# Attention and feed-forward block on eight cores: the second modulation network moved from TensorE to GpSimd and ScalarE, the maxima of four heads instead of seven ahead of the blocks, the last rotation behind them, and stacked rows written two apart

## The chip, the cores and the metric

One Trainium2 chip, all 8 cores. Each core computes one of the 8 batch elements, a sequence of 512 tokens with 512 features, and exchanges nothing with the others. The metric is the device time of the slowest core in microseconds (us), as the median of several runs.

## The reference

Cut to what matters; `c` is the condition vector of 512 numbers of a batch element.

```python
x = rmsnorm(x) * (1 + scale0) + shift0            # scale0, shift0: ternary projection of c
h1 = silu(c @ t1_w1 + t1_b1);  s1, b1 = split(h1 @ t1_w2 + t1_b2)
nx = rms(x) * w_norm1 * (1 + s1) + b1
q, k, v = nx @ wq + bq, nx @ wk + bk, nx @ wv + bv          # 16 heads of 32
q, k = q * cos + rotate_half(q) * sin, k * cos + rotate_half(k) * sin
x = x + softmax(q @ k.T / sqrt(32)) @ v @ wo + bo
h2 = silu(c @ t2_w1 + t2_b1);  s2, b2 = split(h2 @ t2_w2 + t2_b2)   # 512x512, then 512x1024
nx = rms(x) * w_norm2 * (1 + s2) + b2
x = x + (gelu(nx @ w_gate) * (nx @ w_up)) @ w_down          # 2048 hidden features
```

The kernel keeps every factor of a large product as a high and a low half-precision part and multiplies high by high, high by low and low by high.

## The kernel before

Features lie on the 128 partitions, tokens along the free axis, so a 512x512 array is four tiles of 128x512. The code is written by hand for each engine, in order, with semaphores; nothing reorders it. What an engine does next is what stands next in its program, and SP's DMA queue is issued in order too. SP issues all the DMAs.

The order of the work: ternary projection and first norm; first small network t1; second norm; projections of keys and queries in four pairs (`PAIRS_KQ`: keys of heads 0 to 7, queries of heads 0 to 7, then both of heads 8 to 15), each of two PSUM tiles in the two "ring" banks. A pair then goes: ScalarE adds the bias (`rope_bias`, L731), VectorE makes the rotation (`rotation_products`, `rotate`, L1048 to L1059), ScalarE rounds the result to its high part (`rope_high`, L739), VectorE subtracts to get the low part (`rotated_low`, L1066), and SP stacks high and low parts by DMA into the areas `kS` and `qS`, six DMAs a pair (L331). In these areas each head has its key or query three times in 96 rows (high, low, high, and high, high, low), so that one matmul with 96 rows makes the three partial products. A DMA takes 128 partitions (16 features of 8 heads) and writes 16 rows with 8 heads of 512 tokens each.

The softmax needs the maximum of each row of scores before the exponentials. So each head's scores are made twice: once with the queries on the output's partitions, for the maximum (`scores("max", ...)` L507; VectorE reduces in `head_max` L1071), and once transposed, for the probabilities (L509), where 32 more rows (96 to 127 of `kS` and `qS`) subtract the maximum. Those rows hold negated maxima: for four heads at once GpSimd negates and splits them (`negated_maxima`, L384 to L389), TensorE transposes (`transpose_maxima`, L523), ScalarE copies them into `mrow` (L777), and SP writes `mrow` into `qS` (`maxima`, L335), 32 rows in one DMA. Its place in SP's program is behind all 24 stacking DMAs.

`AFTER_QK` is the hand-written order between the projections and the blocks: the maxima of the first `LEAD` = 7 heads, the projection of v in halves (`project_v`), four tasks of the second small network t2 (`t2_layer`), and the first transpose. Then come 16 blocks (`for b in range(H)`). Block b makes four tiles of probabilities' scores (two heads, half of their rows, `block_probs`) with the four maximum tiles of head b + 7 between them as long as there are any, and then the product of the probabilities of block b - 1 with v (`probs_v`, L539). ScalarE takes the exponentials (L791) and, in every even block, copies two heads' results out of PSUM (`copy_pv`, L798); VectorE turns the sums of the same. Every fourth block starts with a wait for its row of maxima (`mrow_in`). Six PSUM banks ("pair") go round among all the tiles of scores, so that a score waits for the reduction or the exponential of the tile six before it. The output projection stands in the last blocks and behind them, then the feed-forward part.

The network t2 before: its first layer is 16 matmuls of one column and its second eight tasks of four such matmuls, three in `AFTER_QK` and five behind the products of blocks 0 to 4 (`T2_STEP`), with `silu` on VectorE between them and a ScalarE copy of one column behind each (`t2_part`, L770). The low parts of the output projection's weights are made on VectorE between the rotations (`low(3, ...)`, L1002).

## Time and profile before

| what | us |
|---|---|
| median of 3 runs (329.96, 330.07, 349.23) | 330.07 |
| the profiled execution, its own time | 307.04 |
| its span on the slowest core (cores 302.6 to 304.9) | 304.9 |
| TensorE busy / VectorE / ScalarE / GpSimd | 275.5 / 181.5 / 142.5 / 12.4 |
| projections of keys and queries begin, end | 43.4, 67.4 |
| from there to block 0 | 67.4 to 94.4 |
| blocks 0 and 1 | 94.4 to 102.8 |
| blocks 2 to 9 | 102.8 to 137.6 |
| blocks 10 to 15, output projection, its norm's start | 137.6 to 171.9 |
| feed-forward part | 171.9 to 304.9 |

The profile shows one execution of the slowest core. An operation's duration contains its latency: TensorE's matmuls of 512 columns show 0.38 us each but start 0.22 us apart, and VectorE's show 0.69 and start 0.61 apart, so costs are taken from starts. Idle time before a group and its releaser stand in square brackets. The chain that ended last is 72% TensorE, 11% VectorE, 7% DMA and 5% ScalarE.

### The profile page before, as it was taken

The numbers are of one execution on the slowest core, as the hardware profiler recorded it, in microseconds if no ns is written. First come the engines' busy times: TensorE is split into PE (matmuls) and PEld (weight loads), VectorE is DVE, ScalarE is ACT, GpSimd is POOL, SyncE is SP. The second block draws the span as 40 slices with busy tenths as digits, with TensorE's granted clock in tenths as the row PEclk, the third lists the DMA queues.
The fourth block names the chain that finished last, engine by engine and source line by source line (L and its number), as shares of the span: only waits on it lengthen the run. The fifth ranks groups of instructions, "written<-read, shape, count | busy, mean of one in ns | idle before, by whom it ended". The sixth has DMA issues, their size and how long they took to land.

```text
span 304.8 us, 3806 instructions; the slowest of 8 cores (302.6 to 304.9 us)
## 1 busy us (share of the span) xinstructions
PE 275.5 (90%) x1420; PEld 134.5 (44%) x1420; DVE 181.5 (60%) x284; ACT 142.5 (47%) x226; POOL 12.4 (4%) x26
## 2 busy tenths in 40 slices
PE   0379959999999998999998898999999999999995
PEld 0279933446445443222323453444444444444442
DVE  0195979897999578862427769973525343431113
ACT  1624756543416475768877715651515151421110
POOL 0002100000000002010100020000000000000000
PEclk9999999998799999999999899999999999999999
DMA  3999998199920050004904132196000000000003
GB/s 103 340 342 337 333 312 249 34 121 121 121 32 9 19 206 0 19 0 117 313 3 156 52 110 97 25 335 260 4 1 0 0 2 0 0 2 0 0 0 138
DMA packets 8272, 32.86 MB, mean 108 GB/s; under 512 B 1184, under 2 KB 4896, under 8 KB 6176
## 3 DMA queue, kind: packets, MB, share of 16 engines
q1 hardware_dynamic: 8256, 32.64, 38.0%
q8 instruction: 11, 0.18, 0.3%
q14 instruction: 5, 0.04, 0.1%
HBM read 27.92 MB, written 1.05 MB: 95 GB/s over the span
## 4 chain that ended last, share of the span: by engine, by line
PE 72%; DVE 11%; DMA 7%; ACT 5%; issue 2%; SPq 2%; POOL 0%; DVEq 0%; ACTq 0%; POOLq 0%
PE ring L417 19%; PE pair L652 13%; PE pair L417 12%; PE ring L539 9%; DVE mx L1071 4%; DMA mods_w<-in_t 4%; PE pair L425 3%; PE pair L509 3%; PE pair L507 3%; DMA attn_area<-qhl 2%; PE pair L549 2%; PE pair L609 2%; PE pair L458 2%; PE ring L609 2%; ACT osb L798 1%
## 5 line engine op out<-in xcount | busy, mean ns | idle before, releaser
L1071 DVE TENSOR_REDUCE mx<-pair 128x1 f32<-128x512 f32 x64 | 39.4, 682 | 7.5 <-PE pair L507 7.2
L652 PE MATMUL pair<-hT,attn_area 128*128 128x512 f16 x192 | 43.6, 379 | 0.0
L417 PE MATMUL pair<-nx,attn_area 128*128 128x512 f16 x168 | 38.1, 379 | 1.0 <-DVE nx L1017 0.5
L417 PE MATMUL ring<-nx,attn_area 128*128 128x512 f16 x168 | 37.4, 379 | 0.0
L791 ACT ACTIVATE probs<-pair 128x512 f32<-128x512 f32 x64 | 33.1, 603 | 2.8 <-PE pair L509 2.5
L539 PE MATMUL ring<-probs,v 128*64 128x512 f32 x128 | 31.0, 604 | 2.1 <-ACT osb L798 2.0
L652 PEld LDWEIGHTS pair<-hT,attn_area 128*128 128x128 f16 x192 | 18.8, 98 | 22.7
L417 PE MATMUL ring<-nx,wqkvo 128*128 128x512 f16 x96 | 24.0, 416 | 3.3 <-DVE nx L1015 3.1
L417 PEld LDWEIGHTS pair<-nx,attn_area 128*128 128x128 f16 x168 | 16.0, 98 | 22.0 <-DVE nx L1017 2.9
L872 ACT CAST hT<-qb 128x512 f16<-128x512 f32 x16 | 9.9, 618 | 33.4 <-DVE qb L1223 32.0
L417 PEld LDWEIGHTS ring<-nx,attn_area 128*128 128x128 f16 x168 | 16.4, 98 | 19.8
L507 PE MATMUL pair<-attn_area 96*128 96x512 f16 x64 | 23.1, 409 | 1.5 <-DVE mx L1071 0.8
L1123 DVE SCALAR_TENSOR_TENSOR attn_area<-mods_w,attn_area 128x1024 f16<-128x1024 f32 x12 | 14.5, 1222 | 14.3 <-ACT attn_area L815 14.3
L509 PE MATMUL pair<-attn_area 128*128 128x512 f16 x64 | 21.0, 381 | 0.5 <-ACT probs L791 0.5
L1103 DVE STREAM_TRANSPOSE y<-ring 32x512 f32<-32x512 f32 x16 | 11.4, 712 | 12.6 <-PE ring L539 12.4
L417 PEld LDWEIGHTS ring<-nx,wqkvo 128*128 128x128 f16 x96 | 10.0, 106 | 17.1 <-DVE nx L1015 3.7
L815 ACT ACTIVATE attn_area<-mods_w 128x1024 f16<-128x1024 f32 x12 | 12.3, 1058 | 10.7 <-PE ring L417 10.6
L1231 DVE TENSOR_TENSOR hT<-qb,hT 128x512 f16<-128x512 f32 x16 | 11.0, 692 | 9.6 <-ACT hT L872 9.6
L539 PEld LDWEIGHTS ring<-probs,v 128*64 128x64 f32 x128 | 8.0, 136 | 17.3 <-issue 13.9
L464 PE MATMUL pair<-absum,ones 128*128 128x1 f32 x8 | 2.3, 358 | 12.9 <-ACT v L681 12.9
L1223 DVE TENSOR_TENSOR qb<-pair,qb 128x512 f32<-128x512 f32 x7 | 4.8, 690 | 15.1 <-PE pair L417 15.1
L798 ACT COPY osb<-ring 32x512 f32<-32x512 f32 x16 | 9.2, 576 | 7.8 <-PE ring L539 7.6
(141 smaller groups left out, 349.7 us busy)
## 6 DMA issues: line engine op xcount, KB each, us to landing
mods_w<-in_gud SPq DMA_DIRECT2D x4, 1536.0 KB, 9.2
mods_w<-in_t SPq DMA_DIRECT2D x1, 3072.0 KB, 15.1
attn_area<-qhl SPq DMA_DIRECT2D x24, 128.0 KB, 6.9
stage<-in_gud SPq DMA_DIRECT2D x2, 1536.0 KB, 7.7
probs<-in_gud SPq DMA_DIRECT2D x2, 1536.0 KB, 8.2
probs<-in_w_proj SPq DMA_DIRECT2D x4, 512.0 KB, 9.2
mods_w<-in_t SPq DMA_DIRECT2D x1, 2048.0 KB, 19.1
attn_area<-in_wqkvo SPq DMA_DIRECT2D x2, 1024.0 KB, 23.8
```

The lines of the kernel that those rows point to most:

```text
L417: mm = nc.tensor.matmul(ps, lhs(p, k), rhs(q, k), start=(k == 0 and p + q == 0), stop=(k == KT - 1 and (p, q) == PARTS[-1]))
L507: mm = nc.tensor.matmul(bank[n], qS[0:96, h, t * P:(t + 1) * P], kS[0:96, h, :], start=True, stop=True)
L509: mm = nc.tensor.matmul(bank[n], kS[:, h, t * P:(t + 1) * P], qS[:, h, :], start=True, stop=True)
L539: mm = nc.tensor.matmul(ring[0][at:at + 2 * HD, :], v[:, k, i, HD * (h % 2):HD * (h % 2 + 2)], probs[:, slot(h, k), :], start=(k == 0), st ...
L609: mm = nc.tensor.matmul(gu_bank[n], wgu[:, 0, p, c, k, f * P:(f + 1) * P], ux[:, q, k, :], start=(k == 0 and p + q == 0), stop=(k == KT - ...
L652: mm = nc.tensor.matmul(bank[m], wdn[:, f // GF % 4, p, f % GF, m * P:(m + 1) * P], hT[:, q, f % 3, :], start=(f == 0 and p + q == 0), sto ...
L791: nc.scalar.activation(probs[:, slot(h, k), :], bank[n], ACT.Exp, scale=1.0 / SQRT_HD).then_inc(bank_free[n], 1)
L798: nc.scalar.copy(osb[at:at + HD, h // HT, :], ring[0][3 * HD * c:3 * HD * c + HD, :]).then_inc(o_copied, 1)
L815: nc.scalar.activation(dst[0], src, ACT.Copy, scale=W_SCALE).then_inc(g_hi, 1)
L1071: nc.vector.tensor_reduce(mx[:, h, t:t + 1], bank[n], AX_X, ALU.max).then_inc(bank_free[n], 1)
L1103: nc.vector.transpose(den_turned[at:at + HD, :], ring[0][HD * (c + 1):HD * (c + 2), :]).then_inc(den_turn, 1)
L1123: nc.vector.scalar_tensor_tensor(out=dst[1], in0=src, scalar=W_SCALE, in1=dst[0], op0=ALU.mult, op1=ALU.subtract).then_inc(g_lo, 1)
```

## The change

- The network t2 leaves TensorE. Its weights are laid out transposed in memory; GpSimd multiplies each 128x512 slice by the condition vector (`t2_multiply`, 4 slices), ScalarE sums along the row with its accumulator (`t2_sum`), GpSimd computes the silu (with a power of -1), TensorE spreads the result over 128 rows in four small matmuls (`z_row`, behind the scores of block 0), ScalarE copies that, GpSimd multiplies 8 more slices and ScalarE sums one in each of blocks 2 to 9. VectorE adds the bias at the end.
- Ahead of the blocks stand the maxima of `INIT` = 4 heads. Blocks 0 and 1 carry two heads of maxima each, blocks 2 to 9 one (`MAX_STEP`). The transposes of the later rows of maxima are at the end of blocks 2, 6 and 10 instead of 1, 5 and 9.
- On VectorE the last pair's `rotate` and `rotated_low` stand behind the 16 maxima; on ScalarE the last `rope_high` stands behind the first row of maxima, and half of the additions to `xT` stand further back.
- The low parts of the output projection's weights are made on GpSimd from a buffer of their own, whose DMA no longer waits.
- The stacking DMAs write every second row of 32 instead of 16 neighbouring rows.

```diff
-LEAD = 7
+INIT = 4
-    uses += [use[0:2] for use in AFTER_QK if use[0] in ("mt", "t2") or use[0] == "v" and use[2] == 0]
+    uses += [use[0:2] for use in AFTER_QK if use[0] == "mt" or use[0] == "v" and use[2] == 0]
...
+AFTER_QK = [("max", 0, 0), ("max", 0, 1), ("v", 0, 0), ("v", 0, 1), ("max", 1, 0), ("v", 1, 0), ("max", 1, 1), ("v", 1, 1),
+            ("max", 2, 0), ("v", 2, 0), ("max", 2, 1), ("v", 2, 1), ("max", 3, 0), ("max", 3, 1), ("v", 3, 0), ("mt", 0), ("v", 3, 1)]
+MAX_STEP = {0: (4, 5), 1: (6, 7), **{b: (b + 6,) for b in range(2, H - 6)}}
+MT_STEP = {g: HT * g - 2 for g in range(1, KT)}
+Z_STEP = 0
+T2_ACC = {b: b - 2 for b in range(2, 2 * KT + 2)}
...
-                            at = block_row * HD + c * (HD // 2)
-                            sp.dma_start(dst[at:at + HD // 2, r * HP:(r + 1) * HP, :], qhl[:, n % 2, c, part, :]).then_inc(stacked[n], 16)
+                            at = block_row * HD + c
+                            sp.dma_start(dst[at:at + HD - 1:2, r * HP:(r + 1) * HP, :], qhl[:, n % 2, c, part, :]).then_inc(stacked[n], 16)
...
+            def t2_multiply(n):
+                nc.gpsimd.tensor_tensor(mods_w[:, n, :], mods_w[:, n, :], cond_all[:, :], ALU.mult).then_inc(t2_product, 1)
+
+            def output_weights_low(k):
+                src = stage_qkvo[3][:, k * D:(k + 1) * D]
+                nc.gpsimd.tensor_scalar(src, src, W_SCALE, None, ALU.mult).then_inc(o_scaled, 1)
+                pool.wait_ge(o_scaled, k + 1)
+                nc.gpsimd.tensor_tensor(wqkvo[:, 3, 1, k, :], src, wqkvo[:, 3, 0, k, :], ALU.subtract).then_inc(o_lo, 1)
+
+            pool.wait_ge(t2_in, 16)
+            pool.wait_ge(q_lo, 6)
+            for n in range(KT):
+                t2_multiply(n)
             negated_maxima(0)
+            pool.wait_ge(t2_dot, KT)
...
+            nc.gpsimd.tensor_tensor(ez[:, 1, :], ez[:, 1, :], minus[:, :], ALU.pow).then_inc(z2_step, 1)
...
+            pool.wait_ge(*ring_read("zrow", 0))
+            t2_multiply(KT)
+            t2_multiply(KT + 1)
             negated_maxima(1)
-            for g in range(2, KT):
-                negated_maxima(g)
-                divide(g - 2)
+            for n in range(KT + 2, 3 * KT):
+                t2_multiply(n)
+            pool.wait_ge(w_hi, 4)
+            output_weights_low(0)
+            output_weights_low(1)
+            divide(0)
+            negated_maxima(2)
...
+            def z_row():
+                ps, filled = ring_turn("zrow", 0)
+                pe.wait_ge(z2_step, 4)
+                for k in range(KT):
+                    mm = nc.tensor.matmul(ps[:, k * P:(k + 1) * P], z[:, 1, k:k + 1].to_broadcast([P, P]), ident32[:, :], start=True, stop=True)
...
+            def t2_sum(n):
+                act.wait_ge(t2_product, n + 1)
+                total = z[:, 1, n:n + 1] if n < KT else y[:, 1, n - KT:n - KT + 1]
+                nc.scalar.activation(mods_w[:, n, :], mods_w[:, n, :], ACT.Identity, accum_out=total).then_inc(t2_dot, 1)
...
+                if b in T2_ACC:
+                    t2_sum(KT + T2_ACC[b])
...
-            for n in range(4):
-                if 0 < n <= HALF_PAIRS:
+            for n in range(3):
+                if n:
                     rotated_low(n - 1)
                 rotation_products(n)
...
+            rotation_products(3)
+            rotated_low(2)
+            for h in range(INIT):
+                for t in range(TT):
+                    head_max(h, t)
+            rotate(3)
             rotated_low(3)
```

TensorE between the projections and block 0. `ring<-nx,wqkvo` are the projections of keys and queries, `ring<-wqkvo,nx` those of v, `pair<-attn_area` scores (L507 and L545 for maxima, L509 and L547 for probabilities), `mods_w` the network t2. Before:

```order
L417 MATMUL ring<-nx,wqkvo 128x512 x96
L417 MATMUL ring<-wqkvo,nx 128x512 x12
L425 MATMUL ring<-vecs,mods_w 128x1 x16
L507 MATMUL pair<-attn_area 128x512 x6
L417 MATMUL ring<-wqkvo,nx 128x512 x6
L507 MATMUL pair<-attn_area 128x512 x2
L417 MATMUL ring<-wqkvo,nx 128x512 x6
L507 MATMUL pair<-attn_area 128x512 x4
L425 MATMUL ring<-z,mods_w 128x1 x4
```

And now, the whole of it up to block 0:

```order
L458 MATMUL ring<-nx,wqkvo 128x512 x96
L545 MATMUL pair<-attn_area 128x512 x4
L458 MATMUL ring<-wqkvo,nx 128x512 x12
L545 MATMUL pair<-attn_area 128x512 x2
L458 MATMUL ring<-wqkvo,nx 128x512 x6
L545 MATMUL pair<-attn_area 128x512 x2
...
L545 MATMUL pair<-attn_area 128x512 x4
L458 MATMUL ring<-wqkvo,nx 128x512 x6
L561 MATMUL ring<-ident,nm 32x128 x4
L458 MATMUL ring<-wqkvo,nx 128x512 x6
L547 MATMUL pair<-attn_area 128x512
```

The first score now stands ahead of v's first product, t2 is gone, and 16 tiles of maxima stand ahead of the first tile of probabilities instead of 28.

ScalarE up to block 0, as it stands now:

```order
L785 CAST qhl<-y 128x512 x2
L790 ACTIVATE v<-ring 128x8x2x32
L796 ACTIVATE xT<-xT,shift_bo 128x512 x2
L737 ACTIVATE mods_w,z<-mods_w 128x512 x2
L790 ACTIVATE v<-ring 128x8x2x32
L737 ACTIVATE mods_w,z<-mods_w 128x512 x2
L790 ACTIVATE v<-ring 128x8x2x32
L796 ACTIVATE xT<-xT,shift_bo 128x512 x2
L803 COPY mrow<-ring 32x512
L827 ACTIVATE ez<-z 128x4
L785 CAST qhl<-y 128x512 x2
L790 ACTIVATE v<-ring 128x8x2x32
```

The last pair's rounding (the second `CAST qhl<-y`) stands behind the copy of the first row of maxima; before, only v's first copy stood between it and the cast of pair 2. SP still issues that pair's six DMAs ahead of the row's.

ScalarE in the blocks. Before, blocks 4 to 6 (`osb` are the copies of two heads' results, `nx` the output of a group of four heads):

```order
L791 ACTIVATE probs<-pair 128x512 x4
L798 COPY osb<-ring 32x512 x2
L770 ACTIVATE y<-ring,vecs 128x1
L791 ACTIVATE probs<-pair 128x512 x4
L802 ACTIVATE nx<-osb,vecs 128x512
L777 COPY mrow<-ring 32x512
L791 ACTIVATE probs<-pair 128x512 x4
```

And now, blocks 5 to 7:

```order
L835 ACTIVATE probs<-pair 128x512 x4
L846 ACTIVATE nx<-osb,vecs 128x512
L737 ACTIVATE mods_w,y<-mods_w 128x512
L835 ACTIVATE probs<-pair 128x512 x4
L842 COPY osb<-ring 32x512 x2
L737 ACTIVATE mods_w,y<-mods_w 128x512
L803 COPY mrow<-ring 32x512
L835 ACTIVATE probs<-pair 128x512 x4
```

A sum of 512 columns stands in each of blocks 2 to 9, and the copy of a row of maxima stands between an even block's copies and the next block's exponentials, where it stood behind an odd block before.

## Rows read from the trace of the kernel before

**Rows 1.** Busy time by stretch: us, busy (instructions) of each engine, PEclk, DMA share, GB/s
```profile
94.40:102.80 8.40, 7.97 (x45) 3.90 (x43) 6.09 (x11) 4.73 (x11) 0.69 (x3) 1.00 0.01 2
102.80:137.60 34.80, 32.88 (x159) 12.19 (x157) 25.92 (x43) 23.57 (x46) 3.83 (x8) 1.00 0.16 53
```

**Rows 2.** Timeline of TensorE: start, us, line, operation, count [idle before <-releaser]
```profile
43.37 24.16 PE L417 MATMUL ring<-nx,wqkvo 128*128 128x512 f16 x96 [3.13 <-DVE nx L1015]
67.37 2.75 PE L417 MATMUL ring<-wqkvo,nx 128*128 128x512 f16 x12
69.96 3.78 PE L425 MATMUL ring<-vecs,mods_w 128*128 128x1 f32 x32
74.59 2.72 PE L507 MATMUL pair<-attn_area 96*128 96x512 f16 x6 [0.85 <-DMA attn_area<-qhl]
...
82.48 0.95 PE L425 MATMUL ring<-z,mods_w 128*128 128x1 f32 x8
...
94.41 0.38 PE L509 MATMUL pair<-attn_area 128*128 128x512 f16 x1
```

**Rows 3.** Timeline of VectorE and ScalarE around the last rotation
```profile
75.53 1.29 DVE L1066 TENSOR_TENSOR qhl<-y,qhl 128x512 f16<-128x512 f32 x2 [1.79 <-ACT qhl L739]
...
79.34 13.37 DVE L1071 TENSOR_REDUCE mx<-pair 128x1 f32<-128x512 f32 x22
...
74.83 1.14 ACT L739 CAST qhl<-y 128x512 f16<-128x512 f32 x2 [4.07 <-DMA attn_area<-qhl]
```

**Rows 4.** Timeline of GpSimd and ScalarE: the first row of maxima
```profile
87.89 0.27 POOL L384 TENSOR_SCALAR nmf<-mx 128x16 f32<-128x16 f32 x1 [49.84 <-DVE mx L1071]
...
89.37 0.58 ACT L777 COPY mrow<-ring 32x512 f16<-32x512 f16 x1 [0.94 <-PE ring L523]
```

**Rows 5.** Stacking: SP's timeline (58 to 67), its landing times, a stretch
```profile
58.49 8.80 SPq L331 DMA_DIRECT2D attn_area<-qhl  x12
...
DMA to landing us min/median/max: 3.5/7.2/9.7
...
66.00:68.00 2.00, 2.00 (x11) 0.88 (x9) 1.91 (x3) 0.43 (x1) 0.00 (x0) 1.00 1.14 113
```

**Rows 6.** The DMA of a row of maxima: 89 to 94 us in 40 slices, landing
```profile
GB/s 0 0 0 0 0 0 0 0 0 0 0 0 0 0 0 0 0 25 188 172 164 172 180 123 25 0 0 0 0 0 0 0 0 0 0 0 0 0 0 0
...
DMA to landing us min/median/max: 2.4/2.5/2.6
```

**Rows 7.** Stretches of 2 us, columns as in Rows 1: TensorE's granted clock
```profile
42.00:44.00 2.00, 0.63 (x2) 0.28 (x3) 1.34 (x2) 1.92 (x3) 0.00 (x0) 1.00 1.10 356
...
74.00:76.00 2.00, 1.41 (x4) 0.59 (x5) 0.47 (x1) 1.14 (x2) 0.00 (x0) 0.50 1.11 123
...
80.00:82.00 2.00, 2.00 (x10) 0.89 (x9) 2.00 (x5) 0.37 (x2) 0.00 (x0) 0.97 1.15 113
```

**Rows 8.** Timeline of TensorE and ScalarE in two blocks without t2
```profile
123.61 1.94 PE L539 MATMUL ring<-probs,v 128*64 128x512 f32 x8
...
127.45 0.39 PE L509 MATMUL pair<-attn_area 128*128 128x512 f16 x1 [0.49 <-ACT probs L791]
...
131.86 1.94 PE L539 MATMUL ring<-probs,v 128*64 128x512 f32 x8
...
125.59 1.18 ACT L798 COPY osb<-ring 32x512 f32<-32x512 f32 x2 [1.11 <-PE ring L539]
```

**Rows 9.** Prices: ScalarE, GpSimd, and VectorE beside a power on GpSimd
```profile
77.65 2.54 ACT L764 ACTIVATE xT<-xT,shift_bo 128x512 f32<-128x512 f32 x4
...
L681 ACT ACTIVATION_READ_ACCUMULATOR v<-probs 128x1 f32 x4 | 0.7, 186 | 0.0
...
L395 POOL TENSOR_TENSOR osb<-osb,y 128x512 f32<-128x512 f32 x3 | 3.8, 1270 | 16.5 <-DVE y L1112 16.5
...
36.67 1.38 POOL L373 TENSOR_TENSOR inv<-ssq,half 128x4 f32<-128x4 f32 x1 [8.82 <-DVE ssq L925]
...
36.50 2.49 DVE L1002 SCALAR_TENSOR_TENSOR wqkvo<-attn_area,wqkvo 128x512 f16<-128x512 f32 x4
```

More of the change, by code:

```diff
@@ L118, in block_probs, with block_max @@
     return [(2 * (b // 2) + c, 2 * (b % 2) + k) for k in range(2) for c in range(2)]
+def block_max(b, t):
+    units = [(h, q) for h in MAX_STEP.get(b, ()) for q in range(TT)]
+    n = len(units) // TT
+    return units[t * n:(t + 1) * n]
 def bank_uses():
-    uses = [("max", h, t) for h in range(LEAD) for t in range(TT)]
+    uses = [("max", h, t) for h in range(INIT) for t in range(TT)]
     for b in range(H):
@@ L1125, in _ @@
             for b in range(H):
[L1126 to L1128 removed]
+                for t in range(TT):
+                    for head, q in block_max(b, t):
+                        head_max(head, q)
                 if b in PV_STEP:
```

154 lines of the change are left out of this document (70 added, 84 removed).

## The prediction

> **What bounds the kernel now.** I read the busy time by stretches first: up to the end of the projections of keys and queries (67.4 us) and behind the attention (171.9 us) nothing of weight is changed, so the question lies in the 104.5 us between. Then TensorE's own order there [rows 2]: v's first product starts at 67.37, t2's first layer follows at 69.96, the first score for a maximum starts only at 74.59, after a wait for the stacking DMAs, and block 0 starts at 94.41. Between 77.7 and 94.4 the bound is VectorE: 22 maxima in a row take 13.37, 0.61 us each. It starts on them late, because the last rotation stands ahead of them, and its low part waits 1.79 for ScalarE's rounding, which had waited 4.07 for the same DMAs [rows 3]. From 102.8 to 137.6 TensorE is the bound (32.88 busy of 34.8), ScalarE has 23.57 and VectorE 25.92 [rows 1]. The reader is to see three engines with loads of 68 to 94% there, so that work moved from one to another isn't free by itself.
>
> **The stacking.** Twelve DMAs (query and key parts of heads 0 to 7) are issued from 58.49 on and move 12 x 0.131 = 1.57 MB at 113 GB/s with all 16 DMA engines busy [rows 5]: 13.9 us. The quickest landing, 3.5, less its own 1.2 of transfer leaves 2.3 of latency. 58.5 + 13.9 + 2.3 = 74.7, which is the 74.59 of [rows 2]: the start of the maxima is set by the rate of these DMAs. They write 16 neighbouring rows each. The DMA of the row of maxima writes 32 rows and runs at 164 to 188 GB/s [rows 6]. The change spreads each DMA over every second of 32 rows. No row shows that pattern; its ends are 113 (no gain) and 211 GB/s, which is one DMA of 0.131 MB per 0.62 us of issue. I take 175, since the 32 rows are the nearest. The roundings of pair 1 can be issued from about 63.5, its 0.79 MB take 4.5, latency 2.3: the maxima can start at **70.3** instead of 74.6. The Trainium skill (SBUF — State Buffer, Door 1: The DMA port swizzle) says that bits 4 to 2 of the row number pick the port, so 16 neighbouring rows reach 4 ports and a step of two over 32 rows reaches 8, and it gives 104 and 189 GB/s. By 189 this step would be 0.3 us earlier; that the step of two works like the full 32 rows no row here shows.
>
> **From there to block 0.** TensorE now has ahead of the last four maxima 12 score and 36 v matmuls, 48 x 0.216 = 10.4 (0.216 is a twelfth of the 2.59 from v's first matmul to the layer behind it [rows 2]), and waits twice some 0.4 for ScalarE to empty v's only PSUM bank: 81.5. VectorE's own 16 x 0.61 = 9.8 from 72 on would be done at 81.8, so it's TensorE that feeds it: last maximum at 81.5 + 0.4 + 4 x 0.61 = **84.3**. t2's first layer (3.8) and three of its second (1.0 each) are gone from TensorE here [rows 2]; in their place GpSimd does four products of 1.27 [rows 9] from 72 to 78, where it stood idle, and ScalarE four sums between its copies of v, where it waits for TensorE anyway. They cost nothing. Then a chain that was hidden before comes into the open. Negation, transpose and copy of the row of maxima take 89.95 - 87.89 = 2.1 [rows 4]: 86.4. Only then ScalarE rounds the last rotated pair (two casts in 1.14 [rows 3], the first out after some 0.8 with a small exponential ahead of it): 87.3. SP issues that pair's six DMAs ahead of the row's DMA, since the row stands behind them in its queue. 0.79 + 0.13 MB at 175 take 5.2, latency 2.3: block 0 starts at **94.8**, against 94.41. **+0.4.** Before, the row's DMA had landed at 92.5 (89.95 and 2.5 [rows 4, 6]) with TensorE still at work on maxima; the three heads fewer that are done ahead (12 x 0.22 = 2.6 on TensorE, 7.3 on VectorE) buy nothing here, because the row's DMA is what ends last. Ends of this term: -1.2 (211 GB/s) and +7.6 (113 GB/s in both places).
>
> **Blocks 0 and 1.** Each now carries eight maxima: 16 x 0.61 = 9.8 on VectorE and 0.3 until the first comes, 10.1 against 8.4 [rows 1]: **+1.7.** TensorE's load without wait would be 24 x 0.216 + 1.0 + 1.9 = 8.1 (the last two are the row of the small network, priced as a t2 layer, and one product of probabilities and v).
>
> **TensorE's clock.** TensorE is done with v at about 87.2 and stands idle until 94.8, 7.6 us. An idle time of 3.1 us up to 43.4 left the granted clock at 1.00; from 70 on, small f32 matmuls and a short wait brought it to 0.50, that is 1.2 GHz, until 80.1, 5.5 us after load came back at 74.6 [rows 7]. So blocks 0 and 1 start at 1.2 GHz. If all of 5.5 us were TensorE's, that costs 2.7; if VectorE hides it, 0. VectorE is the bound in these two blocks with 2.0 to spare, so I take the middle: **+1.3.**
>
> **Blocks 2 to 9.** Before, 34.8: three of them carry a t2 layer of 1.0 on TensorE, and two blocks without one take 131.86 - 123.61 = 8.25. In such a pair ScalarE's two copies end at 126.77, and TensorE waits 0.49, until 127.45, for the exponential behind them to free a PSUM bank [rows 8]. That wait has no slack. The change puts a sum over 512 columns between copy and exponentials: 0.63 (four of such size in 2.54) and 0.19 to read the accumulator, 0.82 [rows 9]. The copy of the row of maxima, in blocks 5 and 9 before, moves to blocks 2, 6 and 10, right behind the sum: 0.58 more in two of four pairs. 4 x (8.25 + 0.82) + 2 x 0.58 = 37.4: **+2.6.** The sums of the odd blocks fall where ScalarE is ahead of TensorE and cost nothing; if that cover goes, 0.8 each, 3.2 in all. The gain of the removed t2 layers (3 x 1.0 on TensorE) is inside the 37.4. Ends: 33.0 (-1.8) if all sums hide, 40.6 (+5.8) if none does. GpSimd has six products, four scalings and subtractions of output weights and two divisions in this stretch. Of a scaling of 512 columns no row tells; between 0.27 (16 columns) and 1.27 (two inputs) I take 0.8, which makes 18 of 37 us, and by either end the first division waits 2 at most.
>
> **The last row of maxima.** It is transposed in block 10 instead of 9. Block 11 takes 2.9 on TensorE; copy 0.6, issue to landing 2.5 [rows 6] and four exponentials ahead of the copy some 0.7 beyond TensorE: 3.8 in all: **+0.9.** The weight loads behind it in SP's queue start some 3 us later; before, they had landed well ahead of their first reader. At nothing I cost the four low parts of the output weights that leave VectorE (0.6 each, three of them beside its waits for ScalarE, the last behind the rotation that now stands behind the maxima) and the wait that SP loses, behind DMAs that are still moving then.
>
> **Sum:** 0.4 + 1.7 + 1.3 + 2.6 + 0.9 = 6.9. The profiled execution took 307.04 with a span of 304.9; the sum would make it 313.9. The median of the runs shown is 330.07, 7% above it, with nothing in the trace to say where; 330.07 + 6.9 = **337.0.**
>
> **Rivals.**
> (a) Not slower: the sums hide in ScalarE's gaps and stacking runs at SP's issue rate. For: ScalarE idles 11.2 of 34.8. Against: the copy-to-exponential handover has no slack. Blocks 2 to 9 take 33.0, block 0 starts at 93.2, blocks 0 and 1 stay at +1.7, no clock loss: -1.8 - 1.2 + 1.7 = -1.3, **328.8**; with blocks at TensorE's bare load (32.88 less 3 x 1.0 = 30) 325.5 and below. It decides from the point where two blocks take under 8.4.
> (b) Stacking stays at 113 GB/s since the step of two gains nothing. Maxima start at 74.6 (+4.3), pair 3 and the row need 8.1 instead of 5.2 (+2.9): **344.2**. Against: [rows 6].
> (c) GpSimd and VectorE get in each other's way. The power on four numbers took 1.38 at 36.67 beside four VectorE instructions with two SBUF inputs each, and those kept 0.62 [rows 9]: VectorE wasn't held up. Here it would hold the last rotation's rounding behind the power, 1.4 on the chain to block 0: **338.4**.
> (d) The clock also falls in TensorE's idle 67.4 to 70.3. Then 5.5 us of the feeding of maxima run at 1.2 GHz: +2.7, **339.7**. Against: 3.1 idle at 43.4 without loss.
>
> **Chances.** Forecast 0.50, (a) 0.22, (b) 0.12, (c) 0.08, (d) 0.08. The range leaves out most of (a) below 330 and the upper half of (b): 330 to 344, with about 0.2 left out. 2% is about what can be told from no change here, 323.5 and 336.7 are its edges. The forecast lies on the upper edge, 337.0; half of its 0.50 goes to each side, 0.24 and 0.26. Slower: 0.24 + 0.12 + 0.06 + 0.06 = 0.48. Faster: 0.10 out of (a). Within: 0.42.
>
> **What would show it.** DMAs of pairs 0 and 1 landed and first score at about 70; stacking rows at 160 GB/s or more. TensorE idle for 7 us before block 0 with the row's DMA as its releaser, clock 0.50 behind it. Blocks 0 and 1 near 10 to 11.5. Waits of TensorE for the exponentials of 1.3 or more in every second block. A first wait at block 12. I am wrong if block 0 starts before 92, if blocks 2 to 9 take under 35, or if GpSimd's 512-column products take far over 1.3.

## The result, and the profile after

The changed kernel takes 335.71 us as the median of six runs (314.11 to 338.36), the kernel before in its six 329.88. In most executions of either kernel, the profiled one of the change among them (cores 6 and 7), two or more cores ran at a lower clock and longer, mostly by 7 to 8%, so the ratio is made from the executions without that: **1.021, 95% interval 1.017 to 1.026**, 314.1 against 307.5, 6.6 us more. Forecast were 337.0 and +6.9. The interval lies on both sides of 2%.

The readings below are of core 0 where no other core is named, and so are the comparisons with the kernel before: its core 0 spans 303.2, that of the change 310.1. The stretches of [rows 1] now:

```profile
94.40:102.80 8.40, 8.16 (x31) 3.78 (x31) 7.32 (x12) 4.55 (x8) 2.49 (x2) 0.72 0.00 0
102.80:137.60 34.80, 30.26 (x134) 9.48 (x134) 26.36 (x43) 24.63 (x51) 20.92 (x21) 1.00 0.20 53
```

In the first, TensorE's granted clock is 0.72 where it was 1.00; in the second TensorE has 30.3 us of work where it had 32.9 and stands idle for 4.5 where it was 1.9, and GpSimd has 20.9 where it had 3.8. Of the 25 matmuls fewer (134 against 159) 24 are those of t2, so the time is lost in waits and not in other work.

TensorE's timeline up to block 0, which answers to [rows 2]:

```profile
68.53 1.02 PE L545 MATMUL pair<-attn_area 96*128 96x512 f16 x4 [1.82 <-DMA attn_area<-qhl]
...
80.71 1.46 PE L458 MATMUL ring<-wqkvo,nx 128*128 128x512 f16 x6
84.47 0.38 PE L561 MATMUL ring<-ident,nm 128*32 128x128 f16 x4 [2.30 <-POOL nm L396]
84.79 2.17 PE L458 MATMUL ring<-wqkvo,nx 128*128 128x512 f16 x6
92.61 0.58 PE L547 MATMUL pair<-attn_area 128*128 128x512 f16 x1 [5.64 <-issue]
...
97.68 1.71 PE L481 MATMUL ring<-ident,z 128*128 128x128 f32 x8
```

The first score for a maximum stands at 68.5 where it stood at 73.3 on this core (74.6 in [rows 2], core 7), and block 0 still starts where it did: at 92.61, before at 92.86. SP shows what the 5.64 wait for: the last pair's six DMAs, and the row's DMA behind them. Below that stand three stretches with the clock in the third column from the right (the last two are DMA share and GB/s):

```profile
86.23 3.77 SPq L337 DMA_DIRECT2D attn_area<-qhl  x6
90.04 0.63 SPq L341 DMA_DIRECT2D attn_area<-mrow  x1
...
attn_area<-qhl SPq DMA_DIRECT2D x24, 128.0 KB, 2.4
```

```profile
66.00:68.00 2.00, 0.72 (x4) 0.10 (x2) 1.78 (x4) 1.25 (x3) 0.00 (x0) 1.00 0.71 195
...
88.00:90.00 2.00, 0.00 (x0) 0.00 (x0) 0.00 (x0) 0.00 (x0) 0.00 (x0) 0.50 0.73 199
96.00:98.00 2.00, 2.00 (x7) 1.07 (x6) 2.00 (x4) 0.98 (x2) 0.00 (x0) 0.50 0.00 0
```

The row's issue at 90.04 and the landing time of such a DMA, 2.5 [rows 6], give 92.5. The stacking DMAs land after 2.4 (last figure of its row) where they took 7.2, at 195 to 199 GB/s. TensorE, VectorE, ScalarE and GpSimd all stand idle from 88 to 90, the clock is at 0.50, and it's still there at 96 to 98 under full load.

In the blocks, TensorE in blocks 3 and 5, and at the start of block 12:

```profile
106.44 1.94 PE L577 MATMUL ring<-probs,v 128*64 128x512 f32 x8
...
111.63 0.39 PE L547 MATMUL pair<-attn_area 128*128 128x512 f16 x1 [1.51 <-ACT probs L835]
...
120.47 0.39 PE L547 MATMUL pair<-attn_area 128*128 128x512 f16 x1 [1.23 <-ACT probs L835]
121.14 0.39 PE L545 MATMUL pair<-attn_area 96*128 96x512 f16 x1 [0.28 <-DVE mx L1119]
...
149.34 1.04 PE L547 MATMUL pair<-attn_area 128*128 128x512 f16 x4 [0.82 <-DMA attn_area<-mrow]
```

And ScalarE's handover from block 2 to block 3:

```profile
108.42 1.18 ACT L842 COPY osb<-ring 32x512 f32<-32x512 f32 x2 [1.28 <-PE ring L577]
109.63 0.63 ACT L737 ACTIVATE mods_w<-mods_w 128x512 f32<-128x512 f32 x1
110.16 0.19 ACT L737 ACTIVATION_READ_ACCUMULATOR mods_w<-mods_w 128x1 f32 x1
110.37 0.58 ACT L803 COPY mrow<-ring 32x512 f16<-32x512 f16 x1
110.98 2.06 ACT L835 ACTIVATE probs<-pair 128x512 f32<-128x512 f32 x4
```

The wait of 0.49 of [rows 8] has become 1.51, and what lies between the copies and the exponentials is the sum and the row's copy.

Below, "product b" is the product of block b's probabilities with v; it stands at the end of block b + 1. The 6.9 us of core 0 come to: product 1 at 106.44 against 103.16, **+3.3**; from there to product 9 36.60 against 34.01, **+2.6**; from product 9 to product 11 7.27 against 6.50, **+0.8**, the wait at block 12; behind it nothing changes by more than 0.3.

The eight cores differ in one term. From block 0's start to product 1 cores 0, 4 and 5 take 13.6 to 13.8, the other five 12.5 to 12.6 (the kernel before 10.3 on all). On those five the clock is back sooner, as here on core 2, where core 0 still has 0.50:

```profile
96.00:98.00 2.00, 2.00 (x15) 1.48 (x14) 2.00 (x5) 1.07 (x3) 0.00 (x0) 1.00 0.00 0
```

### The profile page after: what moved, and what is told of

Its sections match the earlier page's. It is cut to its first block, busy times and chain, and to the rows that moved or that the text cites. A ratio compares the mean times of both kernels' runs of the same rounds, so it can differ in the third digit from the quotient of the medians.

```text
span 334.1 us, 3657 instructions; the slowest of 8 cores (308.5 to 334.1 us)
## 1 busy us (share of the span) xinstructions
PE 290.4 (87%) x1332; PEld 129.9 (39%) x1332; DVE 179.3 (54%) x277; ACT 149.4 (45%) x243; POOL 40.9 (12%) x51
## 4 chain that ended last, share of the span: by engine, by line
PE 62%; issue 13%; DVE 9%; DMA 8%; ACT 4%; SPq 3%; POOL 1%; POOLq 1%; DVEq 0%; ACTq 0%
PE ring L458 22%; PE pair L693 15%; PE pair L458 13%; PE ring L577 6%; DMA mods_w<-in_t 6%; DVE mx L1119 3%; PE pair L545 2%; PE pair L547 2%; DVE y L1141 1%; PE pair L496 1%; DVE attn_area L1011 1%; SPq L311 1%; ACT x2T L728 1%; SPq L337 1%; DMA attn_area<-mrow 1%
## 5 line engine op out<-in xcount | busy, mean ns | idle before, releaser
L693 PE MATMUL pair<-hT,attn_area 128*128 128x512 f16 x192 | 52.7, 436 | 0.0
L458 PE MATMUL pair<-nx,attn_area 128*128 128x512 f16 x168 | 45.5, 436 | 0.4 <-DVE nx L1065 0.4
L458 PE MATMUL ring<-nx,attn_area 128*128 128x512 f16 x168 | 45.3, 436 | 0.0
L547 PE MATMUL pair<-attn_area 128*128 128x512 f16 x64 | 22.3, 394 | 12.5 <-issue 6.2
L693 PEld LDWEIGHTS pair<-hT,attn_area 128*128 128x128 f16 x192 | 20.9, 109 | 29.5 <-issue 29.5
L458 PEld LDWEIGHTS pair<-nx,attn_area 128*128 128x128 f16 x168 | 17.9, 108 | 26.8 <-issue 24.7
L458 PEld LDWEIGHTS ring<-nx,attn_area 128*128 128x128 f16 x168 | 18.3, 109 | 25.8 <-issue 25.8
L545 PE MATMUL pair<-attn_area 96*128 96x512 f16 x64 | 22.9, 401 | 2.8 <-DMA attn_area<-qhl 1.8
L406 POOL TENSOR_TENSOR mods_w<-mods_w,cond_all 128x512 f32<-128x512 f32 x12 | 14.8, 1268 | 45.3 <-DVE qhl L1114 34.1
L859 ACT ACTIVATE attn_area<-mods_w 128x1024 f16<-128x1024 f32 x12 | 12.3, 1058 | 14.0 <-PE ring L458 14.0
L547 PEld LDWEIGHTS pair<-attn_area 128*128 128x128 f16 x64 | 5.9, 100 | 29.7 <-issue 14.2
```

Of the source, the lines that this page charges most:

```text
L406: nc.gpsimd.tensor_tensor(mods_w[:, n, :], mods_w[:, n, :], cond_all[:, :], ALU.mult).then_inc(t2_product, 1)
L458: mm = nc.tensor.matmul(ps, lhs(p, k), rhs(q, k), start=(k == 0 and p + q == 0), stop=(k == KT - 1 and (p, q) == PARTS[-1]))
L545: mm = nc.tensor.matmul(bank[n], qS[0:96, h, t * P:(t + 1) * P], kS[0:96, h, :], start=True, stop=True)
L547: mm = nc.tensor.matmul(bank[n], kS[:, h, t * P:(t + 1) * P], qS[:, h, :], start=True, stop=True)
L693: mm = nc.tensor.matmul(bank[m], wdn[:, f // GF % 4, p, f % GF, m * P:(m + 1) * P], hT[:, q, f % 3, :], start=(f == 0 and p + q == 0), sto ...
L859: nc.scalar.activation(dst[0], src, ACT.Copy, scale=W_SCALE).then_inc(g_hi, 1)
```

## The experiments

Each ratio is to the kernel before on the same chips, with its 95% interval; the change itself stands at 1.0214.

**1. Stacking into 16 neighbouring rows.** The changed kernel, with

```diff
-                            at = block_row * HD + c
-                            sp.dma_start(dst[at:at + HD - 1:2, ...
+                            at = block_row * HD + c * (HD // 2)
+                            sp.dma_start(dst[at:at + HD // 2, ...
```

> The changed kernel, with the stacking DMAs back on 16 neighbouring rows. Theory of the prediction (the rate of these DMAs sets the start of the maxima, and once more, with the last pair in front of the row's DMA, the start of block 0): maxima start at 74.6 instead of 68.5, block 0 some 8 us later than in the changed kernel, a ratio to the kernel before of 1.045 to 1.055. Rival (the DMAs are hidden by the rotations on VectorE, the row's DMA by its latency): under 2 us later, ratio under 1.03.

Measured: 324.53, ratio 1.053 (1.049 to 1.057), the theory's range. TensorE's timeline on its core 2, and the landing time on its page:

```profile
72.68 1.86 PE L545 MATMUL pair<-attn_area 96*128 96x512 f16 x4 [6.76 <-DMA attn_area<-qhl]
...
101.97 0.58 PE L547 MATMUL pair<-attn_area 128*128 128x512 f16 x1 [8.13 <-issue]
```

```profile
attn_area<-qhl SPq DMA_DIRECT2D x24, 128.0 KB, 5.7
```

The step of two is worth 3.2% within the change. On core 2 the maxima start at 72.7 where the change has 68.6, 4 us later, and block 0 at 102.0 where it has 92.6, another 5 for the last pair with the row. Without it the new order would have cost 16 us.

**2. The step of two alone, in the kernel before.** The same two lines the other way round.

> The kernel before, with every stacking DMA on every second row of 32, and nothing else changed. Theory: VectorE's last rotation no longer waits for the stacking of pair 1 (4.07 us of ScalarE's wait go), the maxima start 2.5 to 3 us earlier, and as VectorE bounds the stretch up to block 0, 1.5 to 2.5 us are left at the end: ratio 0.992 to 0.996. Rival (the gain is lost again in TensorE at 1.2 GHz or at block 5): 0.998 to 1.002.

Measured: 307.07, ratio 0.998 (0.995 to 1.001), a miss. The figure is the rival's, but not for the rival's reason: most of the gain wasn't lost later, it never arose. The DMAs land as fast as in the change, but VectorE's maxima start only 0.8 sooner (75.32 against 76.10), because they stand behind the last rotation in its own queue, and block 0 starts at 92.08 instead of 92.86. ScalarE's wait for the DMAs [rows 3] was mostly not what held the maxima. One side effect shows in the stretch in which the clock was 0.50 before [rows 7]:

```profile
74.00:76.00 2.00, 1.12 (x6) 0.29 (x3) 1.85 (x5) 0.79 (x3) 0.00 (x0) 1.00 0.73 205
```

**3. The row of maxima ahead of the last pair on SP.** The changed kernel, with

```diff
             for n, (m, r) in enumerate(PAIRS_KQ):
+                if n == 3:
+                    maxima(0)
...
-            maxima(0)
             maxima(1)
```

> The changed kernel, with the DMA of the first row of maxima issued ahead of the six DMAs of the last pair. Theory: block 0 waits for this DMA alone, which stood behind 3.7 us of issues and a cast; block 0 starts 4 to 4.7 us earlier, and as blocks 0 and 1 stay bound by VectorE the whole is kept: ratio 1.005 to 1.009. TensorE's idle time ahead of block 0 falls from 6 to 2 us, so that its clock stays up, which gives up to 1.3 more. Rival (something else comes due just behind, as the last pair's stacking for head 8 in block 2): under 2 us, ratio over 1.015.

Measured: 311.45, ratio 1.0085 (1.005 to 1.012); the theory holds. Core 0:

```profile
87.78 0.38 PE L548 MATMUL pair<-attn_area 128*128 128x512 f16 x1 [0.55 <-issue]
```

Block 0 starts 4.8 us sooner than in the change, and this core's span, 303.1, is that of the kernel before. The slowest core is 5 us longer, though (308.4): on six of the eight, product 4 and product 8 each ran at the low clock (3.2 to 3.6 us instead of 1.94), and product 9 came 3.3 us later behind product 1 than on the two others (39.9 against 36.6).

**4. Two sums in each odd block, none in the even ones.** The changed kernel, with

```diff
-T2_ACC = {b: b - 2 for b in range(2, 2 * KT + 2)}
+T2_ACC = {b: (b - 3, b - 2) for b in range(3, 2 * KT + 2, 2)}
```

> The changed kernel, with the sums of blocks 2, 4, 6 and 8 moved to blocks 3, 5, 7 and 9, two in each. Theory of the prediction (a sum between copy and exponentials costs its whole 0.82 us, one behind an odd block's exponentials costs nothing): 3.3 us less than the changed kernel, ratio 1.010 to 1.012. Rival (ScalarE has no slack in the odd blocks either, so two sums there take back most): 0 to 1.5 us less, ratio 1.016 to 1.021.

Measured: 312.39, ratio 1.014 (1.010 to 1.018), between the two. From product 1 to product 9 35.10 instead of 36.60. By pairs of blocks (product 1 to 3, 3 to 5, 5 to 7, 7 to 9) the change takes 9.45, 9.29, 9.44, 8.42 and this kernel 8.69, 9.30, 8.70, 8.41: the first and third win 0.75, the others nothing.

**5. No sums in the blocks.** `T2_ACC = {}`; the modulation of the second norm is set to zero, and VectorE waits for GpSimd's last product where it waited for the last sum.

> The changed kernel without ScalarE's eight row sums in blocks 2 to 9: the modulation of the second norm is left at zero, so the output isn't the reference's; GpSimd's products stay. Between the product of block 1 and that of block 9 the changed kernel needs 40.1 us on an undisturbed core, the kernel before 37.3, and the changed one with two sums each in the odd blocks 38.9. The prediction's step has 0.82 in each of four pairs of blocks, 3.3 in all (36.9, ratio 1.010). Rival, from the run with the sums in the odd blocks: in pairs 4/5 and 8/9 VectorE (inversion of the sums of the probabilities ahead of the maxima) ends as late as ScalarE, so that only pairs 2/3 and 6/7 win 0.8 each and the other two 0.2 at most (38.3, ratio 1.014 to 1.016).

The three figures in that text run to product 10 (on core 0 they are 40.1, 37.7 and 38.6), not to product 9; to product 9 they are 36.6, 34.0 and 35.1. Measured: 312.01, ratio 1.014 (1.008 to 1.020), the rival's. To product 9 it takes 35.1 on the five cores whose clock stayed at 1.00 there, by pairs 8.70, 9.30, 8.69, 8.42, the same as with all eight sums in odd blocks. So the sums cost 1.5 us, not 3.3, and where they stand in odd blocks they cost nothing. What bounds the second pair is VectorE, here in the changed kernel from block 4 to block 5:

```profile
117.87 1.46 DVE L1141 STREAM_TRANSPOSE y<-ring 32x512 f32<-32x512 f32 x2 [0.71 <-PE ring L577]
119.36 0.25 DVE L1146 RECIPROCAL rden<-y 128x16 f32<-128x16 f32 x1
119.65 0.71 DVE L1150 STREAM_TRANSPOSE y<-rden 128x512 f32<-128x512 f32 x1
120.39 2.48 DVE L1119 TENSOR_REDUCE mx<-pair 128x1 f32<-128x512 f32 x4
```

Turning and inverting the sums of the probabilities (2.5 us) stand ahead of the four maxima, and the first of these must free its bank for the block's last score. It is at 121.0 and TensorE at 121.14, whatever ScalarE does. The same row of work stands in blocks 8 and 9, where TensorE's last wait for VectorE ends at 139.88.

**6. TensorE kept at work ahead of block 0.** The changed kernel, with

```diff
+            for _ in range(24):
+                nc.tensor.matmul(bank[n], qS[0:96, 0, 0:P], kS[0:96, 0, :], start=True, stop=True)
             for b in range(H):
```

> The changed kernel, with 24 more matmuls of 512 columns on TensorE between v's last product and block 0, where it stood idle; their results go to a bank that the first scores overwrite. 24 x 0.216 = 5.2 us, from the time on at which that bank is free (about 86.5), so block 0 starts no later than 92.6 as before. It prices the clock alone. Theory: with the clock at 1.00 in blocks 0 and 1 they are VectorE's 16 maxima and what stands before, and the product of block 1 comes 1.0 to 1.6 us sooner (128.. in the changed kernel's core 0: from 106.44 to about 105.1); ratio to the kernel before 1.016 to 1.018. Rival 1: VectorE hides the low clock, nothing is won (1.020 to 1.023). Rival 2: the later falls of the clock in blocks 5 and 9 on some cores hang on the state in which block 0 is reached; then they go too and the slowest core wins 4 us more (1.004 to 1.009).

Measured: 312.13, ratio 1.015 (1.009 to 1.021). Core 0, timeline and one stretch:

```profile
86.95 6.55 PE L610 MATMUL pair<-attn_area 96*128 96x512 f16 x24
93.34 0.38 PE L548 MATMUL pair<-attn_area 128*128 128x512 f16 x1
```

```profile
96.00:98.00 2.00, 1.79 (x12) 1.33 (x13) 2.00 (x4) 0.73 (x2) 0.00 (x0) 1.00 0.00 0
```

The extra matmuls began at the low clock and so took 6.55 and put block 0 off by 0.7. Even so product 1 comes at 105.34 instead of 106.44. From block 0's start to product 1 it's 12.0 us, and that on all eight cores, where the change takes 13.8: **1.8 us is the price of the low clock on this core**. On cores 4 and 5 of the change it is 1.6, on the other five 0.5 to 0.6. Three cores still had a product at the low clock in blocks 5 or 9, so rival 2 falls: those falls don't hang on how block 0 is reached.

**7. Edits 3 and 4 together.**

> The changed kernel with both earlier edits: the row's DMA ahead of the last pair's six on SP, and two sums each in blocks 3, 5, 7 and 9. Measured apart they took 1.0085 and 1.0138 against 1.0214 for the change alone. If the two gains add up (4.0 and 2.3 us): 307.8, ratio 0.999 to 1.003. If the falls of the clock in blocks 5 and 9 take them back: 1.005 to 1.009.

Measured: 307.95, ratio 1.001 (0.998 to 1.005). The gains add up (4.0 and 2.3 us apart, 6.2 together), although seven of the eight cores had one product at the low clock, 1.65 us on the path of each (36.75 against 35.10 to product 9).

**8. Seven heads of maxima ahead again.** The changed kernel with `INIT = 7`, one head of maxima in each of blocks 0 to 8, the later transposes in blocks 1, 5 and 9.

> The changed kernel with seven heads of maxima ahead of the blocks again (one head in each of blocks 0 to 8, transposes at the end of blocks 1, 5 and 9), the last rotation between the maxima of heads 3 and 4 and its low part behind head 4's. It prices the number of heads ahead alone. Theory (the row's DMA ends last in any case, so the number of heads ahead changes nothing up to block 0): block 0 at 92 to 94, but TensorE has 12 maxima more to do in its idle time, so the clock stays up, blocks 0 and 1 take 8.4 instead of 10.1, and the last row's wait at block 12 goes: 1.3 + 1.7 + 0.9 = 3.9 less than the change, ratio 1.008 to 1.011. Rival, from the run that had the row's DMA first and two sums in odd blocks besides, and came out at 1.0058 with the clock low behind block 0's start all the same: VectorE's row of 28 maxima and the rotation ends last, block 0 at 93.5 or later at 1.2 GHz, 1.014 to 1.019.

Measured: 310.22, ratio 1.009 (1.006 to 1.012), the theory's range, but by a partly different way. The wait at block 12 is gone, and from block 0's start to product 1 it takes 10.9 to 11.7; but block 0 starts later than in the change, behind the row's DMA, and the clock did fall (mean 0.54, 0.64 and 0.50 from 96 to 100 on cores 0, 1 and 6):

```profile
93.84 0.58 PE L548 MATMUL pair<-attn_area 128*128 128x512 f16 x1 [1.67 <-DMA attn_area<-mrow]
...
141.44 0.38 PE L562 MATMUL ring<-ident,nm 128*32 128x128 f16 x4 [1.39 <-POOL nm L397]
```

The second line stands at the end of block 9. Block 9 carries no maxima here, and from product 7 to product 8 it takes 3.55, in the kernel before 3.54 and in the change 5.58. But the last row's transpose, which stands there again, now waits 1.39 for GpSimd: its program has the division of the second group, which needs VectorE's inverted sums, ahead of the last negation, where the kernel before had it behind.

**9. The same with edits 3 and 4.**

> As the run with the row's DMA first and two sums in each odd block, and seven heads of maxima ahead of the blocks as in the kernel before (one head in each of blocks 0 to 8, the transposes in blocks 1, 5 and 9; the last rotation behind the maxima of five heads' first four). TensorE is at work until block 0, so the clock stays at 1.00. Theory: block 0 at about 93 to 94 (VectorE's 28 maxima from 70 on: 70 + 17.1 + rotation 2.6 = 90, and what follows), blocks 0 and 1 at 8.4, the row of maxima in block 9: 0.995 to 1.000. Rival: with VectorE's maxima and rotation in a row block 0 starts only at 95 or later: 1.003 to 1.007.

Measured: 310.02, ratio 1.006 (1.003 to 1.009), the rival's range; a miss, though not for the rival's reason. Block 0 starts at 91.0 to 93.5 and not at 95 (on core 0 at 93.48, with VectorE's maxima as its releaser). What the theory had wrong lies behind it: the clock did fall (0.50 from 94 to 98 on cores 0, 3 and 7), it takes 12.3 to 12.5 to product 1 where the kernel before takes 10.3, and in block 9 TensorE waits 1.37 for GpSimd's negation. With the row's DMA first, four heads ahead did better than seven, 1.001 against 1.006; the two intervals just overlap.

**10. The handover reordered.** Edits 3 and 4, and in ScalarE's blocks, where the copy of a row moves too,

```diff
-                for h, k in block_probs(b):
+                for t, (h, k) in enumerate(block_probs(b)):
                     exponentials(h, k)
-                if b in PV_STEP:
+                    if t == 0 and b - 1 in LATE_COPY:      # LATE_COPY = (2, 4, 6, 8)
+                        copy_pv(PV_STEP[b - 1])
+                        for use in after_step(b - 1):
+                            maxima_row(use[1])
...
+                if b in PV_STEP and b not in LATE_COPY:
                     copy_pv(PV_STEP[b])
```

Not shown here are the edits for the three other orders that the next text names: the inversion behind the first maximum, the last row of maxima in block 10, and the sums ahead of an output copy.

> The run with the row's DMA first and two sums in odd blocks (1.0014), and the handovers in the blocks reordered: in blocks 3, 5, 7 and 9 ScalarE takes the first exponential ahead of the two copies of results and of the row's copy; VectorE inverts the sums in blocks 5 and 9 behind the first maximum instead of ahead of the four; the sums stand ahead of a group's output copy; the last row of maxima is transposed ahead of block 9's product in block 10 and copied right behind block 10's exponentials. Theory (in a pair of blocks TensorE waits first for the exponential behind the copies, and in blocks 5 and 9 longer for the maximum behind the inversion): pairs 2/3 and 6/7 go from 8.7 to 7.8 at most, pair 4/5 from 9.3 to 8.1 (VectorE's load), pair 8/9 from 8.1 to 10.1 to 7.8, the wait of 0.84 at block 12 goes; 4 to 6 us less in all, ratio 0.982 to 0.989. Rival: ScalarE's own load (8 exponentials of 0.515, two sums 1.64, copies 1.18, row 0.58 = 7.5 of a pair) or a copy that now comes late for the next product takes it back: 0.993 to 1.000.

Measured: 306.39, ratio 0.998 (0.994 to 1.002), a miss: the rival's range. To product 9 core 0 takes 36.37 instead of 35.10. The row's copy now came too late for block 4, and again for block 8 (0.95):

```profile
106.93 0.39 PE L551 MATMUL pair<-attn_area 128*128 128x512 f16 x1 [1.02 <-DMA attn_area<-mrow]
```

What is won is the wait at block 12 (product 9 to product 11 6.38 instead of 7.3) and the falls of the clock in blocks 5 and 9.

**11. The same handover in the kernel before**, with the step of two, and the inversion behind the first maximum in block 5 alone.

> The kernel before with stacking by every second row (measured alone at 0.9979), and in blocks 3, 5, 7 and 9 the first exponential ahead of the copies of results, in block 5 the inversion behind the first maximum. It tells whether that handover bound the kernel before too. Between the products of blocks 1 and 9 that kernel took 37.3; TensorE's bare load there is 8 x 3.72 + 3 x 1.0 = 32.8 and VectorE's 8.1 in pair 4/5. Theory: the wait of 0.49 goes in each pair and what VectorE's inversion costs in pair 4/5: 2.5 to 3.5 us less, ratio 0.986 to 0.990. Rival: TensorE's wait moves to the copies or to VectorE: 0.995 to 0.999.

Measured: 307.23, ratio 0.998 (0.994 to 1.002), where the step of two alone gave 0.998: nothing won, as the rival has it. (From product 1 to 9 the kernel before takes 34.0 and this one 34.7; the 37.3 in that text is the slip of experiment 5.) The wait went over to the product itself:

```profile
106.50 1.94 PE L541 MATMUL ring<-probs,v 128*64 128x512 f32 x8 [0.28 <-ACT osb L800]
```

Two heads' results have one PSUM bank. Copies ahead of the exponential hold the scores back, copies behind it hold the next product back: 0.3 to 0.5 in blocks 3 and 5 here, against 0.49 for the exponential in block 7 before. In block 9, where no maxima lie between, the product's wait grew from 0.64 to 1.30.

**12. Rows of maxima in ScalarE's gap.** Edits 3 and 4, and

```diff
+                for use in after_step(b):          # TensorE: blocks 2, 6, 10, ahead of the product
+                    transpose_maxima(use[1])
                 if b:
                     probs_v(b - 1)
...
+                for use in after_step(b):          # ScalarE: right behind the exponentials
+                    maxima_row(use[1])
                 if b in PV_STEP:
                     copy_pv(PV_STEP[b])
...
+                    if t == 0 and b - 1 in (4, 8): # VectorE: behind the first maximum of blocks 5 and 9
+                        invert_sums(PV_STEP[b - 1] // 2)
```

> The run with the row's DMA first and two sums in odd blocks (1.0014), with three orders changed and the copies of results left ahead of the exponentials: the transposes of the later rows of maxima stand ahead of the product in blocks 2, 6 and 10 and their copies behind those blocks' exponentials, where ScalarE waits for the product anyway; the inversion of the sums stands behind the first maximum of blocks 5 and 9; the sums of the small network stand ahead of a group's output copy. Theory, from the runs that put the first exponential ahead of the copies (0.9979 twice, no gain over the copies first in the kernel before): the results of two heads have one PSUM bank, read by two ScalarE copies and VectorE's turn before the next product may write it, so a wait of 0.4 to 0.7 in a pair of blocks stays in either order, and only the row's copy (0.6 in pair 2/3 and 6/7 each), the inversion's part and the wait of 0.84 at block 12 can go. That is 1.5 to 2.5 less than 307.95: 305.5 to 306.5, ratio 0.992 to 0.998; with no wait of TensorE over 1.3 left in the blocks the falls of its clock in blocks 5 and 9 should go as well, then 0.988 to 0.992. Rival: ScalarE is full in blocks 4 and 5 and gives it back as a wait in block 6: 0.998 to 1.002.

Measured over five rounds: **304.97, ratio 0.989 (0.987 to 0.992)**, the theory's figure for the case in which the falls of the clock go too, 3.3 us under the kernel before and some 10 under the change. TensorE's waits on core 0 (from blocks 3, 6, 10 and 11) and the place of the row's copy on ScalarE:

```profile
103.65 0.39 PE L551 MATMUL pair<-attn_area 128*128 128x512 f16 x1 [0.49 <-ACT probs L839]
...
116.69 0.39 PE L549 MATMUL pair<-attn_area 96*128 96x512 f16 x1 [0.52 <-DVE mx L1125]
...
134.09 0.38 PE L565 MATMUL ring<-ident,nm 128*32 128x128 f16 x4 [1.04 <-POOL nm L400]
...
137.94 1.94 PE L581 MATMUL ring<-probs,v 128*64 128x512 f32 x8 [0.63 <-ACT osb L846]
```

```profile
100.21 0.58 ACT L807 COPY mrow<-ring 32x512 f16<-32x512 f16 x1
```

No core had a product at the low clock in this profiled execution. Against experiment 7 the way to product 9 is 0.5 shorter where no clock fell, and the wait at block 12 (0.9) is gone: 1.4. The start of product 1 doesn't differ in the middle of the eight cores (100.5 in both). With one fall of the clock fewer (1.65) that makes 3.1 of the 3.3 between the slowest cores of the two profiled executions (305.0 and 301.7), and of 3.7 between the ratios. The wait of 1.04 for GpSimd's last negation, as in experiments 8 and 9, is the largest that is left in the blocks.

## Why the prediction was right, and where it wasn't

**The sum** was 6.9 and the difference 6.6 by the ratio or 6.9 on core 0. Its three subtotals also fit on that core: 3.4 up to the end of block 1 (3.3), 2.6 (2.6), 0.9 (0.8). Within them single steps missed, in both directions, and on core 1, which is the longest of cores 0 to 5, the total is made of other terms. That the total came out so close is in part luck.

- **Stacking** at 175 GB/s: it ran at 195 to 199, landed after 2.4, and the maxima started 4.7 sooner than before on core 0 (68.5 against 73.3), 4.3 in the middle of the eight cores, where 4.3 was forecast. The Trainium skill (SBUF — State Buffer, Door 1: The DMA port swizzle) ties the rate to the number of ports, 104 GB/s for 16 rows and 189 for 32. By that page of the Trainium skill the first score would have come 0.3 sooner than the forecast; the trace agrees with its rates, with 195 to 199 for a step of two and 113 for 16 neighbouring rows.
- **Block 0** was forecast 0.4 later and came 0.25 earlier on core 0, 0.1 later in the middle of the eight. The chain was the forecast one, negation, transpose, copy, rounding, six DMAs and then the row's. It began with the last maximum, at 82.7, 10.1 ahead of block 0's old start, which is where the forecast had it. From there to SP's first issue at 86.2 it took 3.5 instead of 3.0, since GpSimd was slowed (below); from that issue to block 0 it took 6.4 instead of 7.5: six issues of 0.63 and the row's 2.5 from issue to landing, where the sum had 5.2 at 175 GB/s and 2.3. That the row's place in SP's queue sets block 0 is shown by experiment 3.
- **Blocks 0 and 1**: without the low clock they take 12.0 to product 1 where the kernel before takes 10.3, so 1.7 as forecast. **The clock** was sized at 1.3 as a middle between 0 and 2.7. It cost 1.8 on core 0, 1.6 on two more and 0.5 to 0.6 on the other five.
- **Blocks 2 to 9** were forecast at 37.4 and took 37.5, but with wrong terms. The forecast had four pairs of blocks of 8.25, each with a sum of 0.82 that nothing hides, and the row's copy of 0.58 in two. Without sums the pairs, counted from the start of block 2, take 8.69, 9.30, 8.69 and 9.30 (experiment 5): the first and third have the row's copy, the second and fourth VectorE's inversion ahead of the four maxima, a wait that the forecast left out. The 8.25 came from a pair that has neither. With the sums it's 9.45, 9.29, 9.45, 9.29: they cost 0.75 in two pairs and nothing in the other two, 1.5 instead of 3.3. Two errors of opposite sign, 1.8 less for the sums and 1.8 more for the pairs themselves, cancelled.
- **Where the 2.6 lies**: by pairs of products the kernel before took 9.23, 9.67, 8.41, 6.70 and the change 9.45, 9.29, 9.44, 8.42. The first two hardly changed, as two layers of t2 went from TensorE in the first and one in the second; the third got the sum and the row's copy; and the fourth got 1.7, because block 9 now carries maxima. Without them, in experiment 8, block 9 costs what it did before.
- **The last row**: 0.9 forecast, a wait of 0.82 read.
- **GpSimd**: 1.27 for a product, as forecast; a scaling of 512 columns took 1.49 instead of 0.8. In the change neither reached the path.
- **Rival (c)**, that GpSimd and VectorE hold each other up: they do, and the one held up was GpSimd. The negation of 16 columns took 0.64 beside VectorE's rotation and 0.28 alone, VectorE's two adds kept their 1.29:

```profile
82.83 0.64 POOL L391 TENSOR_SCALAR nmf<-mx 128x16 f32<-128x16 f32 x1 [6.28 <-DVE mx L1119]
...
104.83 0.28 POOL L391 TENSOR_SCALAR nmf<-mx 128x16 f32<-128x16 f32 x1 [2.24 <-DVE mx L1119]
...
113.07 1.50 POOL L411 TENSOR_SCALAR stage_o<-stage_o 128x512 f32<-128x512 f32 x1
```

```profile
82.66 1.29 DVE L1107 TENSOR_TENSOR y<-hT,x2T 128x512 f32<-128x512 f32 x2
```

With the cast behind it (0.41 instead of 0.20) that put 0.57 on the chain to block 0, a term that the sum didn't have. The power took 1.04, and VectorE's two subtractions that started beside it kept their 1.29, so the 1.4 of the rival didn't come. The Trainium skill (SBUF — State Buffer, Who interferes with whom) has the later of two such instructions blocked until the other ends. For the negation that fits; the power and the subtractions show as running beside each other on all cores looked at (0, 1, 2 and 4), against that rule. Rivals (b) and (d) fell with 195 GB/s and a clock of 1.00 at 68 to 70.

**The falls of the clock in the blocks** are a term that the forecast didn't have. In the change, core 1 had two:

```profile
120.00:122.00 2.00, 1.72 (x6) 0.61 (x7) 2.00 (x4) 2.00 (x5) 0.99 (x1) 0.70 0.01 4
122.00:124.00 2.00, 2.00 (x6) 0.24 (x2) 0.81 (x2) 0.37 (x2) 1.54 (x4) 0.50 0.00 0
```

Its product 4 took 3.63, and from product 1 to product 9 it took 39.97 instead of 36.60. It spans 312.4, core 0 310.1, and cores 2 to 5 at most 310.2. So about 2 of the 6.6 by which the slowest core is longer are falls, although its block 0 to product 1 was a quick one (12.6).

**Not shown** is why the clock falls there, and on some cores only of those that execute the same program, as in experiment 3 on six of eight. In every kernel of this record the products that took over 3 us are product 4 or product 8, at the end of block 5 or 9, behind waits of TensorE of 1.5 us in that block in two pieces, as here on core 2 of experiment 9 (1.23 and 0.28 in the change):

```profile
116.75 0.39 PE L549 MATMUL pair<-attn_area 128*128 128x512 f16 x1 [0.48 <-ACT probs L837]
118.17 0.39 PE L547 MATMUL pair<-attn_area 96*128 96x512 f16 x1 [1.03 <-ACT probs L837]
118.49 3.54 PE L579 MATMUL ring<-probs,v 128*64 128x512 f32 x8
```

The same waits left the clock at 1.00 on other cores, and so did a wait of 1.51 in one piece in blocks 3 and 7 of the change on every core. Where no wait before these products was over 0.8, as in the kernel before and experiment 12, no such fall was seen. Experiment 10 has one fall elsewhere, on core 7 behind a wait of 2.54 for the row's DMA in block 4.

## What to carry to other kernels

When work is taken from the bounding engine, first ask what follows it in the queue of the engine that receives it: here four of the sums stood in the one handover without slack and two of them cost 0.75 each; moving them by one block made them free. A DMA that the next stage waits for shouldn't stand behind six that it doesn't need yet; that one place in a queue put block 0 off by 4.8 us. And a total that comes out right doesn't prove its terms: only the division by pairs of blocks, and a run without the sums, showed that two were wrong. Nor does one core stand for all: the term for the clock was 1.8 on one and 0.5 on another in the same execution.

## What was not expected of the hardware

- A DMA that writes every second row of 32 runs as fast as the row's DMA over 32 rows: 195 to 199 GB/s and 2.4 us to landing, against 113 and 7.2 over 16 neighbouring rows of the same bytes (5.7 in experiment 1). Alone, in the kernel before, it brought 0.2%, within the interval of no change.
- On GpSimd a scaling with one input of 128x512 f32 takes 1.49, longer than a product of two inputs, 1.27.
- In blocks with 1.5 us of waits among full matmuls, in two pieces, the granted clock fell to 0.50 on some cores and not on others (core 1 alone of cores 0 to 5 in the change, 6 of 8 in experiment 3, 7 of 8 in experiment 7), and each fall cost 1.65 us on the path.
- The same idle time ahead of block 0, 5 to 6 us, cost between 0.5 and 1.8 us on the cores of one execution, by how soon the clock was back (at 96 on core 2, after 98 on core 0).
